# An adapter whose weights are generated from a condition: stage-one filler products, split last chunks, x pieces and one store moved

## The diff under test

- The last turn of stage one is unrolled; products whose result nobody reads (`keep_busy`, 512 columns, into `bank[0]`) stand behind the sums of turns 1 to 3, one behind the first chunk of a group and two behind the second (none behind the last two chunks of stage one).
- x's piece 0 is loaded ahead of the last Wdd chunk, piece 6 two steps earlier. Four units of x are turned and two `down` units are made before stage two's steps (before: two and one).
- The last Wdd chunk and the second to last Wdu chunk are loaded in halves, the last Wdu chunk in a half and two quarters, each with a semaphore and transposes of its own.
- The left half of batch 0 is stored ahead of the loads of Wdu chunks 14 and 15 (before: behind all loads).
- Batch 3's rows 0 to 3 are stored once in whole rows (before: left and right half apart). New tables for the steps and for the order of the last units; GpSimd finishes 20 units.

The diff, cut to its core:

```diff
...
 UNITS = [(b, i, 4, q * QD, QD) for q in range(2) for b in range(EARLY) for i in range(0, I, 4)]
-UNITS += [(b, i, 2, 0, HALF) for b in range(EARLY, B) for i in range(0, I, 2)][:-2]
-UNITS += [(b, i, 4, 2 * QD, QD) for b in range(EARLY) for i in range(0, I, 4)]
-UNITS += [(2, 0, 4, 2 * QD, QD), (2, 4, 2, 2 * QD, QD), (2, 6, 2, 2 * QD, QD)]
+UNITS += [(2, i, 2, 0, HALF) for i in range(0, I, 2)]
+UNITS += [(3, i, 2, 0, HALF) for i in range(0, 4, 2)]
+UNITS += [(b, i, 4, 2 * QD, QD) for b in range(B - 1) for i in range(0, I, 4)]
...
 UNITS += [(b, i, 4, 3 * QD, QD) for b in range(1, B - 1) for i in range(0, I, 4)]
-UNITS += [(B - 1, i, 2, HALF, HALF) for i in range(0, I - 4, 2)]
-UNITS += [(B - 1, i, 2, c, HALF) for i in range(I - 4, I, 2) for c in (0, HALF)]
+UNITS += [(3, i, 2, HALF, HALF) for i in range(0, 4, 2)]
+UNITS += [(B - 1, i, 2, c, HALF) for i in range(4, I, 2) for c in (0, HALF)]
...
 BANK_COLS = 2 * HALF
-POOL_UNITS = 21
+POOL_UNITS = 20
 UP_RING = 3
-TURN_AT = {0: 2, 1: 3, 2: 4, 3: 5, 4: 6, 5: 7, 8: 8, 9: 9, 10: 10, 11: 11, 12: 12, 13: 13}
-DOWN_AT = {0: 1, 1: 2, 2: 3, 3: 4, 4: 5, 5: 6, 6: 7, 9: 8, 10: 9, 11: 10, 12: 11, 13: 12, 15: 13}
...
-UP_COUNT = {8: 1, 9: 1, 14: 2, 16: 1, 17: 1, 18: 2, 19: 1, 20: 2, 21: 1, 22: 1, 23: 1, 24: 1, 25: 1, 26: 1, 27: 1, 28: 1}
+EARLY_TURNS, EARLY_DOWNS = 4, 2
+TURN_AT = {0: 4, 1: 5, 3: 6, 4: 7, 5: 8, 7: 9, 9: 10, 11: 11, 15: 12, 18: 13}
+DOWN_AT = {0: 2, 1: 3, 3: 4, 4: 5, 5: 6, 6: 7, 7: 8, 8: 9, 10: 10, 12: 11, 15: 12, 19: 13}
+LATE = (DOWN_UNITS - 2, DOWN_UNITS - 1)
...
+UP_COUNT = {9: 1, 11: 1, 13: 1, 14: 1, 16: 2, 17: 1, 18: 1, 20: 1, 21: 2, 22: 1, 23: 2, 24: 1, 25: 1, 26: 1,
+            27: 1, 28: 1}
...
+UP_BEFORE_DOWN = {LATE[0]: POOL_UNITS + 7, LATE[1]: POOL_UNITS + 9}
...
 USE_OF = {use: k for k, use in enumerate(BANK_USE)}
-X_LOAD_AT = {0: 0, 2: 1, 4: 2, 6: 3, 10: 4, 12: 5, 14: 6}
-STORES = [(b, slice(0, I), slice(0, HALF)) for b in range(B - 1)] + [(B - 1, slice(0, 4), slice(0, HALF))]
+X_LOAD_AT = {0: 1, 2: 2, 4: 3, 6: 4, 8: 5, 12: 6}
+STORES = [(b, slice(0, I), slice(0, HALF)) for b in range(3)]
 STORES += [(0, slice(i, i + 2), slice(HALF, D)) for i in range(0, 4, 2)] + [(0, slice(4, I), slice(HALF, D))]
-STORES += [(b, slice(i, i + 4), slice(HALF, D)) for b in range(1, B - 1) for i in range(0, I, 4)]
-STORES += [(B - 1, slice(0, 4), slice(HALF, D))]
+STORES += [(b, slice(i, i + 4), slice(HALF, D)) for b in range(1, 3) for i in range(0, I, 4)] + [(3, slice(0, 4), slice(0, D))]
 STORES += [(B - 1, slice(i, i + 2), slice(0, D)) for i in range(4, I, 2)]
+HALVED = CHUNKS - 2
...
         w_loaded = [sem(f"w_loaded{n}") for n in range(RING_U)]
-        last_loaded = sem("last_loaded")
+        half_loaded = [sem(f"half_loaded{n}") for n in range(CHUNKS - 1 - HALVED)]
+        last_loaded = [sem(f"last_loaded{n}") for n in range(len(LAST_K))]
+        half_loaded_d = sem("half_loaded_d")
...
                 sp.dma_start(w[:, slot, :], chunk).then_inc(w_loaded[slot], 16)
+            def load_halves(chunk, slot, summed, half_sem):
+                sp.wait_ge(chunk_summed, summed)
...
+                sp.dma_start(w[:, slot, 0:half], chunk[:, 0:half]).then_inc(w_loaded[slot], 16)
+                sp.dma_start(w[:, slot, half:K * H], chunk[:, half:K * H]).then_inc(half_sem, 16)
+            def load_last(chunk, slot, summed):
+                sp.wait_ge(chunk_summed, summed)
+                for n, (k0, k1) in enumerate(LAST_K):
+                    sp.dma_start(w[:, slot, k0 * H:k1 * H], chunk[:, k0 * H:k1 * H]
+                                 ).then_inc(last_loaded[n] if n else w_loaded[slot], 16)
...
                     c = TURN_CHUNKS * it + u
+                    if isinstance(it, int) and c == CHUNKS - 1:
+                        load_x(0)
+                        load_halves(wdd_chunks[c], u, c - RING_D + 1, half_loaded_d)
+                        continue
...
                 turn(it)
+            turn(TURNS - 1)
...
                     load_x(X_LOAD_AT[2 * t])
+                if t == HALVED:
+                    store(*STORES[0])
                 summed = CHUNKS + t - RING_U + 1 if t >= RING_U else CHUNKS + t - RING_D + 1 if t < RING_D else None
-                if t < CHUNKS - 1:
+                if t < HALVED:
                     load_chunk(wdu_chunks[t], slot_u(t), summed)
-                    continue
-                sp.wait_ge(chunk_summed, summed)
...
-                sp.dma_start(w[:, slot_u(t), 0:half], wdu_chunks[t, :, 0:half]).then_inc(w_loaded[slot_u(t)], 16)
-                sp.dma_start(w[:, slot_u(t), half:K * H], wdu_chunks[t, :, half:K * H]).then_inc(last_loaded, 16)
+                elif t < CHUNKS - 1:
+                    load_halves(wdu_chunks[t], slot_u(t), summed, half_loaded[t - HALVED])
+                else:
+                    load_last(wdu_chunks[t], slot_u(t), summed)
             load_x(len(X_PIECES) - 1)
-            stores = 0
-            for b, rows, cols in STORES:
+            stores = 1
+            for b, rows, cols in STORES[1:]:
...
                     dve.wait_ge(w_loaded[u], 16 * (it + 1))
+                    if isinstance(it, int) and TURN_CHUNKS * it + u == CHUNKS - 1:
+                        transpose(u, *LAST_K[0])
+                        dve.wait_ge(half_loaded_d, 16)
+                        for k0, k1 in LAST_K[1:]:
+                            transpose(u, k0, k1)
+                        continue
...
                 turn(it)
+            turn(TURNS - 1)
...
             dve.wait_ge(base_ready, 1)
-            for t in range(CHUNKS - 1):
+            for t in range(CHUNKS):
                 dve.wait_ge(w_loaded[slot_u(t)], 16 * loads_u(t))
-                transpose(slot_u(t), 0, K)
-            t = CHUNKS - 1
-            dve.wait_ge(w_loaded[slot_u(t)], 16 * loads_u(t))
-            transpose(slot_u(t), *LAST_K[0])
-            dve.wait_ge(last_loaded, 16)
-            for k0, k1 in LAST_K[1:]:
-                transpose(slot_u(t), k0, k1)
+                if t < HALVED:
+                    transpose(slot_u(t), 0, K)
+                    continue
+                transpose(slot_u(t), 0, K // 2)
+                if t < CHUNKS - 1:
+                    dve.wait_ge(half_loaded[t - HALVED], 16)
+                    transpose(slot_u(t), K // 2, K)
+                    continue
+                for n in range(1, len(LAST_K)):
+                    dve.wait_ge(last_loaded[n], 16)
+                    transpose(slot_u(t), *LAST_K[n])
...
                         store_group(2 * it + n - 1)
-                    if n == 1 and isinstance(it, int):
...
                 copy_x(2 * j + 1)
+            copy_group(GROUPS - 3, (GROUPS - 3) % 2)
+            store_group(GROUPS - 3)
+            copy_group(GROUPS - 2, (GROUPS - 2) % 2)
+            copy_x_unit(0)
+            copy_x_unit(1)
+            store_group(GROUPS - 2)
             copy_group(GROUPS - 1, (GROUPS - 1) % 2)
-            copy_x_unit(0)
+            copy_x(4)
             store_group(GROUPS - 1)
-            copy_x_unit(1)
+            copy_x(5)
...
             copy_down(0)
+            copy_x_unit(3)
+            copy_down(1)
...
             copy_group(2 * GROUPS - 1, 1)
-            for j in LAST_DOWNS:
+            copy_up(UP_BEFORE_LAST)
+            for j in LATE:
...
-                copy_up(e)
-            for j in LAST_DOWNS:
+            for j in LATE:
...
                                         ALU.add).then_inc(group_added, 1)
-            add_bu(0)
-            add_bu(1)
+            for j in range(EARLY_TURNS):
+                add_bu(j)
...
                     finish_unit(e)
-            for j in LAST_DOWNS:
+            for e in range(UP_BEFORE_LAST, POOL_UNITS):
+                finish_unit(e)
+            for j in LATE:
...
-                finish_unit(e)
...
             pe.wait_ge(st_ready, Q)
+            def sum_last(first_turned, slot, a):
+                for n, (k0, k1) in enumerate(LAST_K):
+                    sum_chunk(first_turned + n, 1, slot, a, k0, k1, final=k1 == K)
+            def keep_busy(count):
+                for _ in range(count):
+                    nc.tensor.matmul(bank[0][:, 0:D], ident[:], base_d[:], start=True, stop=True)
...
                         pe.wait_ge(g_ready, 2 * it + n - 1)
+                    if isinstance(it, int) and c == CHUNKS - 1:
+                        sum_last(CHUNKS, u, acc[n])
+                        continue
+                    if isinstance(it, int) and c == CHUNKS - 2:
+                        turn_x_unit(0)
+                        turn_x_unit(1)
+                        turn_down_group(GROUPS - 2, 0)
...
                     if u == LOWS:
-                        if isinstance(it, int):
...
                             pe.wait_ge(base_d_summed, 1)
-                        turn_down_group(2 * it, 0)
-            turn(0)
...
+                        if not (isinstance(it, int) and it == TURNS - 1):
+                            turn_down_group(2 * it, 0)
...
```

(172 more changed lines are left out.)

## What the kernel has to compute

```python
# x (4, 1024, 512), h (4, 128); Wd (128, 512), Wu (512, 128)
# Wdd (128*512, 128), Wdu (512*128, 128); all float32
dWd = ((h @ Wdd.T + bdd) * 0.1).reshape(B, 128, 512)
dWu = ((h @ Wdu.T + bdu) * 0.1).reshape(B, 512, 128)
down = relu(einsum('bld,bnd->bln', x, Wd + dWd) + bd)
out  = x + einsum('bln,bdn->bld', down, Wu + dWu) + bu
```

## Where the time went without the edit

| | before |
|---|---|
| median time | 209.91 us |
| time of the profiled execution | 209.92 us |
| its span, first to last instruction | 208.0 us |
| PE (TensorE) busy | 168.5 us (81%) |
| DVE (VectorE) busy | 154.5 us (74%) |
| POOL (GpSimd) busy | 74.1 us (36%) |
| ACT (ScalarE) busy | 57.4 us (28%) |
| moved by DMA | 85.10 MB, 409 GB/s over the span |
| of it read and written | 76.55 MB, 8.39 MB |
| mean granted TensorE clock | 0.967 of full |
| chain that ended last | DMA 48%, PE 35%, DVE 13% |

### Its profile

The page is one execution under the profiler, slowest core; times in us unless marked ns, Lnnn a source line. Parts: engine busy times, 40 slices in busy tenths (PEclk is TensorE's granted clock), DMA queues, the critical chain, the costliest instruction groups (busy, mean ns, idle before and its releaser), DMA issues.

```text
span 208.0 us, 2975 instructions
## 1 busy us (share of the span) xinstructions
PE 168.5 (81%) x1180; PEld 102.2 (49%) x1180; DVE 154.5 (74%) x58; ACT 57.4 (28%) x104; POOL 74.1 (36%) x59
## 2 busy tenths in 40 slices
PE   1045599938494959599999999999999998899991
PEld 0010045514041414178766856687667644569990
DVE  2368999789999999947646794485999988975272
ACT  2000101411111111025444534454435452425100
POOL 2000000000000000009558726987475988569200
PEclk9999999999888878799999999999999999999999
DMA  6999999999999999999999999999999999999897
GB/s 208 438 416 435 422 435 422 428 425 432 425 432 425 435 422 435 419 427 417 435 421 427 416 436 425 411 439 425 432 422 428 428 422 416 416 382 377 295 328 282
DMA packets 14151, 85.10 MB, mean 409 GB/s; under 512 B 950, under 2 KB 8123, under 8 KB 8892
## 3 DMA queue, kind: packets, MB, share of 16 engines
q1 hardware_dynamic: 14128, 84.94, 98.8%
q10 hardware_dynamic: 12, 0.00, 0.0%
HBM read 76.55 MB, written 8.39 MB: 408 GB/s over the span
## 4 chain that ended last, share of the span: by engine, by line
DMA 48%; PE 35%; DVE 13%; SPq 2%; issue 1%; DVEq 0%
DMA w<-in_L_cond_Wdd_dram 26%; DMA w<-in_L_cond_Wdu_dram 22%; PE acc L559 14%; DVE w L327 13%; PE bank L680 9%; PE dn L656 7%; PE bank L645 4%; SPq L250 1%; PE gt L573 1%; PE gt L589 1%; PE gt L576 1%; DVE xs L369 0%; SPq L278 0%; SPq L281 0%; SPq L282 0%
## 5 line engine op out<-in xcount | busy, mean ns | idle before, releaser
L327 DVE STREAM_TRANSPOSE w<-w 128x4096 f32<-128x4096 f32 (+2 forms) x34 | 142.2, 4190 | 38.1 <-DMA w<-in_L_cond_Wdu_dram 24.4
L559 PE MATMUL acc<-w,st 128*32 128x512 f32 (+2 forms) x544 | 73.4, 666 | 32.5 <-DVE w L327 32.5
L506 POOL TENSOR_TENSOR xs<-xs,bu_all 128x1024 f32<-128x1024 f32 x16 | 37.8, 2367 | 102.7 <-PE bank L645 102.6
L559 PEld LDWEIGHTS acc<-w,st 128*32 128x32 f32 x544 | 15.9, 119 | 69.4 <-issue 37.5
L680 PE MATMUL bank<-wu_b,down 128*128 128x128 f32 (+1 forms) x208 | 31.7, 303 | 0.0
L680 PEld LDWEIGHTS bank<-wu_b,down 128*128 128x128 f32 x208 | 27.7, 191 | 7.8 <-issue 5.0
L656 PE MATMUL dn<-xt,wd_b 128*128 128x256 f32 x128 | 30.5, 382 | 0.0
L513 POOL TENSOR_TENSOR xs<-up_s,xs 128x512 f32<-128x512 f32 (+1 forms) x21 | 25.3, 1222 | 11.3 <-ACT up_s L457 11.3
L656 PEld LDWEIGHTS dn<-xt,wd_b 128*128 128x128 f32 x128 | 23.1, 190 | 3.4 <-issue 0.8
L397 ACT ACTIVATE g_rows<-acc 128x512 f32<-128x512 f32 x16 | 9.6, 598 | 39.7 <-PE acc L559 39.7
L439 ACT ACTIVATE xt<-bank 128x512 f32<-128x512 f32 x32 | 17.4, 596 | 8.5 <-PE bank L645 8.5
(11 more groups left out here) (32 smaller groups left out, 31.0 us busy)
## 6 DMA issues: line engine op xcount, KB each, us to landing
w<-in_L_cond_Wdd_dram SPq DMA_DIRECT2D x16, 2048.0 KB, 12.6
w<-in_L_cond_Wdu_dram SPq DMA_DIRECT2D x15, 2048.0 KB, 22.8
xs<-in_x_dram SPq DMA_DIRECT2D x8, 1024.0 KB, 20.9
out_dram<-xs SPq DMA_DIRECT2D x9, 512.0 KB, 4.0
out_dram<-xs SPq DMA_DIRECT2D x3, 1024.0 KB, 21.4
w<-in_L_cond_Wdu_dram SPq DMA_DIRECT2D x2, 1024.0 KB, 16.2
out_dram<-xs SPq DMA_DIRECT2D x2, 256.0 KB, 3.4
base_d<-in_L_cond_Wd_dram SPq DMA_DIRECT2D x1, 256.0 KB, 7.9
```

The source lines that it names most:

```text
L327: nc.vector.transpose(part, part).then_inc(w_turned, 1)
L506: nc.gpsimd.tensor_tensor(xs[:, b, i0:i0 + UNIT_I], xs[:, b, i0:i0 + UNIT_I], bu_pair, ALU.add).then_inc(bu_added, 1)
L559: last = nc.tensor.matmul(a[TILE * place:TILE * (place + 1), k0 * SIDE:k1 * SIDE] .rearrange("p (k l) -> p k l", l=SIDE), st[:, r, low * T ...
```

## Expected

The prediction took loads to bound both stages, with the last chunk's sum and TensorE's work after it setting the end: 209.9 + 0.8 (later VectorE end) - 0.3 (better fed transition) = 210.4 us, range 208.4 to 211.4.

## Measured

New time over old: 1.0065, so slower.

The changed kernel takes 211.11 us (median of 11 runs, 210.86 to 212.93) against 209.81 us of the kernel before in the same sessions: a ratio of 1.0065, 95% interval [1.0051, 1.0079]. It is slower by 1.3 us. Its profiled execution took 211.25 us against 209.92, with a span of 209.5 us, 1.5 more than before.

A forecast was written before the change was run, and what follows sets the result against it.

The forecast's parts named there:

- the likeliest case: Whole kernel: 210.4 us, within 0.5% of the time before, chance 0.53.
- another mechanism: Stage one and the last loads: extra products and the store's wait run the queue dry 1 us more, 211.5 us; slower 0.24.
- The store delays the last chunk by its own transfer: Last loads: the 1.05 MB store takes 2.8 us ahead of chunks 14 and 15; VectorE ends near 186.5, 0.8 later.
- After the last sum TensorE takes 17.2 us in the new order too: After the last sum: same transposes, down units and products, so TensorE again works 17.2 us without a gap.
- The last sum follows the last transpose: End of the loads: VectorE's end, 0.8 us later, sets how soon the last chunk is summed.
- The last add and store follow as before: Kernel's end: the last add and store follow TensorE's work as before, with no time added.
- A better fed transition gives back 0.3 us: Between the stages: a slightly better fed transition may give back 0.3 us.
- The filler in stage one gives nothing: Stage one, 60 to 80 us: the full clock gains nothing, as the queue already moves 427 GB/s at share 1.00.
- TensorE behind the loads in stage one: Stage one: extra products put TensorE behind the loads; with the store's wait, 211.5 us; slower by over 0.5% 0.24.
- a queue run dry by the store's wait: Ahead of the last two loads: store waits for GpSimd, queue dry 1 us more, 211.5 us; slower by over 0.5% 0.24.
- the bytes left to store: Kernel's end: bytes left to store set it, so the moved megabyte shortens it to 208.0 us; faster by over 0.5% 0.23.

## Afterwards

### Why the prediction was right and where it was not

The measured 211.11 us lies in the range of 208.4 to 211.4, but the likeliest case, 210.4 and within 0.5% of before, was not what came: the kernel is slower by 0.65%. The direction of the sum, a loss, was right. That the range held is in part luck: three terms missed by about 0.3 us each, all the same way, and the upper end of the range stood for another mechanism, which did not come.

**The main cause.** The last sum ends 1.1 us later, and two things hold it there, one close behind the other. First, the new tables put the turned units of x, the down units and the first up units at steps that leave TensorE without work for 5.7 us between 95 and 157 us (before: 0.5). That work is then in the way later: TensorE has no pause at all up to the last sum, which ends at 187.6 us even when the last loads come sooner. Second, with the store of 1.05 MB ahead of the last two chunks VectorE ends its transposes at 186.56 instead of 185.76, so that the sum can't end before 187.3 even without that backlog. Undoing only one is worth next to nothing: with the store put back alone the kernel took 211.26 us (ratio to before 1.0052), and with the units put alone at the earliest steps at which the landings give them something to work on 210.86 us (1.0044). With both it took 209.15 us and was 0.35% faster than before (ratio 0.9965, interval [0.9954, 0.9976]), where the change was 0.65% slower. As that kernel keeps the filler products, the loads in halves and quarters, the earlier pieces of x and the new order of the last units, these do not make the kernel slower than before; what each of them is worth alone was not measured.

**The store delays the last chunk by its own transfer** (predicted: half of chunk 14 at 177.2, VectorE's end near 186.5, 0.8 later). Measured: 177.01, 186.56, 0.80 later. This step held. The 0.80 is a difference of two things: the changed kernel with the store put back ended its transposes at 185.37, 0.4 sooner than before, so the smaller pieces gain 0.4 and the store costs 1.2. In the kernel before, with chunk 14 in one piece, the same store made VectorE's end 2.44 us later and the time 3.9 us longer, so the split chunks hide about half of its 2.4 us.

**After the last sum TensorE takes 17.2 us in the new order too.** Measured 17.29 against 17.23. This step held.

**The last sum follows the last transpose.** This step failed. The prediction took the new tables to be free, since the same units stood ahead of and behind the last sum. It did not ask when they could be worked on. The sum came 1.02 us after the last transpose instead of 0.71, so it ended 0.3 us later than VectorE alone would have had it, and TensorE ended 1.17 us later instead of 0.8.

**The last add and store follow as before.** The prediction had that term at zero. In the profiled executions they took 0.33 us longer (3.85 against 3.52); the queue was idle in part from 190 to 196 us and full behind that. By the medians little more than 0.1 us of it is left (1.3 us in all, 1.17 of it TensorE's end), and its cause is open: in the four other traces with this order of the last units and such an idle stretch this last step took 3.55 to 4.18 us.

**A better fed transition gives back 0.3 us.** It gave nothing: chunk 13 was transposed from 171.94 on, before the change from 171.97 on.

**The filler in stage one gives nothing.** In the profiled execution that held: the clock from 60 to 80 us rose from 0.83 to 1.00 and the queue moved 426 GB/s, before 427. No kernel without the filler alone was run.

In sum: predicted 0.8 - 0.3 = 0.5 us; along the path of the two traces it is 0.8 (VectorE's later end) + 0.37 (TensorE late behind it) + 0.33 (last store) = 1.5 us of span, of which 1.3 us show in the times. These are places on the path and not prices of single changes: with denser placing of the units the store's place alone was worth 1.7 us (210.86 against 209.15).

**The rivals.** For a slower end the prediction named TensorE behind the loads in stage one and a queue run dry by the store's wait. Neither came: chunk 13 was there at the same time, and from 165 to 185 us the queue moved 416 GB/s at a share of 1.02. TensorE fell behind in stage two, and by its tables. For a faster end it named the bytes left to store. The kernel that left that megabyte for the end again was the fastest, so they do not set the end.

### What to carry to other kernels

When work is moved between steps of a fixed order, look for when each piece's inputs are there, and then at the engine's pauses ahead of the point that counts: busy without a pause there means that data which come sooner are worth nothing. Here two limits lay within half a microsecond of each other and hid one another, so undo such limits together as well as singly before either is called harmless. And tables fitted to one state of the work are no undoing of new ones when that state has changed as well: put back alone they made this kernel 2 us slower. A store put ahead of the last loads uses the queue earlier and still delays all loads behind it, which costs wherever the last load is on the path.

### What the runs showed of the hardware that was not expected

The filler products (matmuls in stage one whose result nobody reads) do not always keep the clock up. The stretches 50 to 60 and 60 to 70 us of the changed kernel:

```profile
50.00:60.00 10.00, 8.83 (x56) 3.69 (x55) 9.10 (x3) 1.29 (x3) 0.00 (x0) 1.00 1.00 424
60.00:70.00 10.00, 8.81 (x56) 3.60 (x54) 9.10 (x3) 1.44 (x3) 0.00 (x0) 1.00 1.02 434
```

and of the changed kernel with the store put back behind the loads and the old tables in stage two, whose stage one is the same:

```profile
50.00:60.00 10.00, 10.00 (x37) 4.03 (x40) 9.10 (x3) 1.22 (x2) 0.00 (x0) 0.61 1.02 415
60.00:70.00 10.00, 10.00 (x71) 3.95 (x63) 9.11 (x3) 1.22 (x2) 0.00 (x0) 1.00 0.96 405
```

Here the granted clock was 0.61 in the first stretch, that is for most of it at the lower of its two levels, 1.2 GHz, TensorE was busy for all of 10 us with the filler among it, and the queue fell to 405 GB/s in the second; chunk 13's transpose began at 172.86 instead of 172.04 us in the kernel with the old tables alone, which differs from it by the store's place only. So in this execution TensorE, at the lower clock and with the filler to do, held back a stage that the loads bound otherwise. It was one profiled execution.

A wait of TensorE can cost more than its own length. In the three traces in which it waited over 3 us at once in stage two (3.37 us in both kernels with the old tables, 3.23 in the kernel before with the store ahead), the granted clock fell to 0.50 within 2 us behind the wait, and the sum behind it took 3.56, 3.33 and 2.76 us instead of 1.92. It does not always: in stage one of the kernel before, a wait of 3.13 us was followed by a sum of 1.92 us, and one of 2.98 us by a sum of 3.26.

The right-half stores go in pieces of 1 KB and move 336 to 344 GB/s at a share of 1.02 to 1.04 (196 to 202 us of the changed kernel), the whole rows behind them 385 to 421 GB/s. The loads of 2 MB move 419 to 434 GB/s in the stretches of 10 us from 40 to 80 us. The Trainium skill, "DMA: Bandwidth & Descriptors", section "Bandwidth", gives 425 GB/s for a load of 16 MB into SBUF, issued from GpSimd, with the other core of the pair idle; the loads here, 2 MB each and one behind the other on SyncE's queue, agree.
